# Unread products of a matrix of ones on TensorE at five points of the layers

**Trace summary.** The page is one execution under the profiler, slowest core; times in us unless marked ns, Lnnn a source line. Parts: engine busy times, 40 slices in busy tenths (PEclk is TensorE's granted clock), DMA queues, the critical chain, the costliest instruction groups (busy, mean ns, idle before and its releaser), DMA issues.

```text
span 447.7 us, 12884 instructions; the slowest of 8 cores (440.8 to 447.7 us)
## 1 busy us (share of the span) xinstructions
PE 414.5 (93%) x4639; PEld 315.5 (70%) x4639; DVE 345.3 (77%) x882; ACT 319.1 (71%) x608; POOL 224.1 (50%) x223
## 2 busy tenths in 40 slices
PE   7999999798999978799998999899998999998896
PEld 6755668465777746567867778688677677676776
DVE  4946574677989787779998998889877879789535
ACT  1667645565888857659788798788896787787764
POOL 0200300348586446766586485476655675664600
PEclk8999999989999998999999999989998999999989
DMA  7885440000002000004000120004000100000000
GB/s 179 247 247 154 153 149 0 1 1 1 9 9 96 3 0 2 14 1 143 1 3 15 34 110 4 5 9 143 2 1 8 43 4 2 1 2 3 3 0 19
DMA packets 20620, 20.40 MB, mean 46 GB/s; under 512 B 6735, under 2 KB 17742, under 8 KB 19790
## 3 DMA queue, kind: packets, MB, share of 16 engines
q1 hardware_dynamic: 20126, 19.25, 14.1%
q10 hardware_dynamic: 432, 0.33, 0.3%
HBM read 19.37 MB, written 0.20 MB: 44 GB/s over the span
## 4 chain that ended last, share of the span: by engine, by line
PE 43%; issue 22%; POOL 14%; DVE 13%; ACT 5%; DMA 1%; DVEq 0%; ACTq 0%; POOLq 0%
PE ps L761 8%; PE ps L547 6%; PE ps L915 6%; PE ps L663 5%; POOL arena L2261 4%; PE ps L890 4%; POOL arena L2282 4%; PE ps L854 3%; PE ps L687 2%; POOL arena L2274 2%; PE ps L640 2%; PE ps L941 2%; PE ps L971 2%; POOL arena L2291 1%; DMA ident<-const_eye 1%
## 5 line engine op out<-in xcount | busy, mean ns | idle before, releaser
L547 PE MATMUL ps<-ident,arena 128*128 128x128 f32 x475 | 78.1, 285 | 15.2 <-DVE arena L1972 7.6
L547 PEld LDWEIGHTS ps<-ident,arena 128*128 128x128 f32 x475 | 57.3, 146 | 39.5 <-issue 16.6
L761 PE MATMUL ps<-wqk,xa 128*128 128x512 f32 (+1 forms) x156 | 78.2, 619 | 1.4 <-issue 0.5
L915 PE MATMUL ps<-arena,wvo 128*128 128x128 f32 (+1 forms) x608 | 76.2, 279 | 0.9 <-ACT arena L1396 0.6
L915 PEld LDWEIGHTS ps<-arena,wvo 128*128 128x128 f32 x608 | 72.3, 195 | 2.5 <-ACT arena L1396 2.2
L2274 POOL TENSOR_TENSOR arena<-arena,small 128x512 f32<-128x512 f32 x34 | 35.5, 1044 | 66.1 <-DVE small L1898 66.0
L2267 POOL TENSOR_TENSOR arena<-arena 128x512 f32<-128x512 f32 x40 | 50.8, 1270 | 12.1 <-DVE arena L1866 12.1
L2291 POOL TENSOR_TENSOR arena<-arena,small 128x512 f32<-128x512 f32 (+1 forms) x38 | 36.3, 955 | 37.1 <-DVE small L1940 37.1
L2261 POOL TENSOR_TENSOR arena<-arena 128x512 f32<-128x512 f32 x34 | 43.3, 1274 | 23.0 <-DVE arena L1856 22.9
L2282 POOL TENSOR_TENSOR arena<-arena,small 128x512 f32<-128x512 f32 x40 | 41.8, 1045 | 4.9 <-DVE small L1898 4.1
L890 PE MATMUL ps<-arena 64*128 64x256 f32 (+1 forms) x304 | 39.8, 379 | 2.1 <-ACT arena L1371 0.9
(11 more groups left out here) (176 smaller groups left out, 803.1 us busy)
## 6 DMA issues: line engine op xcount, KB each, us to landing
wqk<-in_L_ffn_Wqkv SPq DMA_DIRECT2D x6, 1024.0 KB, 6.8
w1b<-in_L_ffn_W SPq DMA_DIRECT2D x6, 341.0 KB, 7.3
arena<-in_L_attn_x SPq DMA_DIRECT2D x4, 256.0 KB, 6.9
KT<-values_by_channel SPq DMA_DIRECT2D x2, 512.0 KB, 10.8
KT<-in_L_ffn_Wo SPq DMA_DIRECT2D x2, 512.0 KB, 9.3
arena<-values_by_channel SPq DMA_DIRECT2D x2, 512.0 KB, 6.6
arena<-in_L_ffn_Wo SPq DMA_DIRECT2D x2, 512.0 KB, 7.6
w2b<-in_L_ffn_W SPq DMA_DIRECT2D x12, 64.0 KB
```

What stands on the lines that cost most here:

```text
L547: return nc.tensor.transpose(o, i, ident[0:n, 0:n])
L761: return mm(o, tokens_in(e, 0)[:, c:], wqk[:, w:w + 512], start=True, stop=True)
L915: last = mm(op[:, c:].rearrange("p (w q) -> p w q", q=W), wvo[:, o:o + P], of_head(j), start=(h == FIRST_OUT and j == 0), stop=(h != FIRST ...
```

**Timings so far.**

| what | before |
|---|---|
| time, median of 3 runs | 449.66 us |
| profiled execution, its own time | 449.5 us |
| span of its slowest core (core 0) | 447.7 us |
| spans of all cores | 440.8 to 447.7 us |
| PE busy on core 0 | 414.5 us, 93% |
| DVE, ACT, POOL busy on core 0 | 345.3, 319.1, 224.1 us |
| chain that ended last | PE 43%, issue 22%, POOL 14%, DVE 13%, ACT 5% |

**Task.**

```python
def local(i, x):                                  # DEPTH = 6, DIM = 128
    x = attn_layer(shift_tokens(x), Wqkv[i], q_scale[i], k_scale[i], Wo[i]) + x
    x = ffn_layer(shift_tokens(x), ln_g[i], ln_b[i], W1[i], b1[i], W2[i], b2[i]) + x
    return x

def attn_layer(x, Wqkv, qs, ksc, Wo):
    q, k, v = split(x @ Wqkv)                     # 16 heads of 64
    q, k = rotary(l2norm(q) * qs), rotary(l2norm(k) * ksc)
    return local_attention(q, k, v) @ Wo          # softmax over 64 keys in a window of 32

def ffn_layer(x, g, bln, W1, b1, W2, b2):
    xn = (x - mean(x)) / sqrt(var(x) + 1e-05) * g + bln
    a, gate = split(xn @ W1 + b1)
    return a * gelu(gate) @ W2 + b2
```

**Modification.** A helper `kept_warm(e, k)` makes k unread products of the ones matrix (128x128 by 128x128, f32) into PSUM bank 5, after waits that keep this bank free of live data. It is called at five points of TensorE's list: with 12 products before `normed_by_channel(3)`, and with 5 products before `queries_by_channel(6, 0)`, `normed_by_channel(10)`, `normed_by_channel(13)` and `normed_by_channel(18)`.

```diff
+            def kept_warm(e, k):
+                need(pe, "a_pT0", e)
+                need(pe, "v_kk0", e + 1)
+                need(pe, "a_sqk0", e + 1)
+                need(pe, "a_xnT", e - 2)
+                unread(k, 5)
...
                 values(n - 1, 0)
                 scores(n - 1, 1)
+                if n == 5:
+                    kept_warm(4, 12)
+                if n == 12:
+                    kept_warm(11, 5)
+                if n == 15:
+                    kept_warm(14, 5)
                 normed_by_channel(n - 2)
...
                 gate(n - 2)
                 up(n - 2)
+                if n == 6:
+                    kept_warm(5, 5)
                 queries_by_channel(n, 0)
...
             probs_by_key(19, 0)
             values(19, 0)
+            kept_warm(19, 5)
             normed_by_channel(18)
             down(17, 1)
```

**Forecast.** The prediction took TensorE, busy 93% of the span, to bound the layers. Five falls saved 8.5 us, less 1.0 us for products, gave 442.2 us; one and a half falls left made it 444.7 us, range 441.2 to 449.2 us.

**Effect.** Change in run time: -1.0%.

The changed kernel takes 445.6 us (median of 4 runs, 445.35 to 446.31) against 449.71 us before (median of 4, 449.09 to 449.85): a ratio of 0.990 with a 95% interval of 0.9866 to 0.9934. It is faster, by 1.0%.

The account below looks back on a forecast made before the run.

Parts of the forecast that it names:

- main line: At the five points, full products fill TensorE's waits and prevent falls of its clock; predicted time 444.7 us.
- The price of one fall: Behind the last four points on core 0: four further falls explain 6.9 us against core 4, about 1.7 us each.
- The price of the products: At the five points: 0.2 us too long at n = 5, about 0.8 us at the last, 1.0 us in all.
- The falls that are left: On the slowest of eight cores: one and a half falls probably remain, giving 444.7 us instead of 442.2 us.
- The other side: Falls move to neighbouring waits on some core, which also pays the products: 450.7 us; slower by over 0.2% had chance 0.10.

**Why the prediction was right in its main line, and where it missed.**

**The cause.** The prediction said that the gain is the clock of TensorE: its waits for the normed tokens or queries at the five points are followed by a fall of the clock, a stretch at 1.2 instead of 2.4 GHz, and full products in these waits prevent it. That is what happened, and it is the main cause of the 4.1 us gained. All 22 falls behind the five points, over the eight cores, vanished. The layers became 2.4 us shorter in the mean of the cores (316.9 to 314.5 us) and 5.3 us on the slowest one (321.2 to 315.9 us). It is shown, not only argued: with the same instructions and waits but products of one column, the falls came back (22 of them again, spread differently) and the kernel took 450.5 us, as before the change (1.0018, 0.9994 to 1.0042). With the full products moved to just behind the waits it took 453.5 us. And over six profiled kernels the open wait at n = 5 was followed by a fall on 23 of 24 cores, the filled one on none of 24; at n = 12 it was 14 against none, at n = 15 11 against none. One sentence of the prediction went too far: that most of TensorE's idle time in the layers is followed by a fall. On core 0 it idled for 20.5 us there before the change, and the waits at the five points are 6.3 us of that.

**The price of one fall.** The prediction took 1.7 us for each of five, from 6.9 us of difference between the slowest and the fastest core over four falls. Two things were wrong in this step. The 6.9 us also held a pause of 1.49 us on core 0 at 242.81 us, put down to issue and not to the clock; it made its step 1.3 us longer (18.6 against 17.3 us). And a fall costs what the work behind it is worth on the path: 1.5 us at n = 12, 1.7 us at n = 15, 1.4 us at n = 6 and 1.7 us in the last step, but only 0.4 to 0.8 us at n = 5, where TensorE, when it is not slowed, reaches GpSimd's normed queries sooner and waits 0.52 us for them. With the twelve products at n = 5 left out, the step that holds n = 5 and 6 took 33.2 to 33.6 us with the fall and 32.8 us without, and the kernel 446.3 us against 445.6.

**The price of the products.** Forecast was 1.0 us: 0.2 us at n = 5 and 0.8 us at the last point. Measured are 0.1 us at n = 5 (32.9 us for the step, against 32.8 us with neither products nor fall) and 0.3 us at the last (14.3 against 14.0 us). There the wait for the tokens was only 0.27 us, but the next product waited 0.35 us for ScalarE anyway, and the unread products took up that wait as well. At n = 12 and 15 they are free, as forecast: 16.6 and 16.1 us with and without.

**The falls that are left.** The prediction left one and a half on the slowest core. The slowest one had one in the layers, near 391 us behind a wait of 0.79 us that had brought none before; that cost 1.6 us (17.6 against 16.0 us). What the prediction did not count is the stage before the layers. It varies by core, from 115.4 to 117.8 us in this profile. It took up to 122.8 us on one core with the twelve products at n = 5 left out, where the granted clock was 0.57 from 7 to 23 us and 0.51 from 93 to 100 us. The slowest core began the layers 1.3 us later than the slowest one before (117.8 against 116.5 us). So 5.3 us gained in the layers became 4.0 us in the span (447.7 to 443.7 us) and 4.1 us in the time.

**The sum.** It was forecast as 8.5 us for five falls less 1.0 us for the products less one and a half falls (2.5 us), 5.0 us in all; 4.1 us came. That it is so near is in part luck, for its terms miss in both directions. On core 0, for which it was made, the five falls less the products were worth 6.5 us and not 7.5 (the steps that hold them: 34.8 to 32.9 us, the second figure from cores 4 and 5, 18.1 to 16.6, 17.8 to 16.1 and 15.7 to 14.3). One fall of 1.6 us was left on the slowest core and not 2.5 us' worth. And two terms were not in it at all: the pause of 1.49 us is gone from core 0's old place, and the slowest core began its layers 1.3 us later. Core 0 itself gained 6.2 us. Its step with n = 5 and 6 has lost both falls and still takes 34.7 us against 34.8, since a pause of 1.50 us, again put down to issue, now stands there among the score products. That pause moved; it did not vanish.

**Which points matter.** The prediction weighed all five alike. Without the two groups at n = 12 and n = 15 the kernel took 448.8 us (0.9973, 0.9947 to 0.9999), so they carry most of the gain. Without those at n = 6 and at the last point it took 445.7 us (0.9925, 0.9897 to 0.9953), no slower than the whole change within what the runs can tell: only one core fell at n = 6 and none at the last point. That these two groups are worth their place is not shown.

**The other side.** The forecast's way to a slower kernel, falls that move to other waits, is real but small: two of eight cores had one new fall each, near 391 us, and one of them was the slowest.

**What to carry to other kernels.**

Where TensorE bounds a stage and waits (falls followed waits of 0.79 to 2.48 us here, and at the last point a run of shorter ones), compare the same group of products behind the wait with one elsewhere, on several cores. A length of 2.9 against 1.5 us is the clock, and it can cost more than the wait. Fill such a wait with unread products as large as those used here and as long as the wait; they cost 0 to 0.1 us there. But the saving is only what the next wait doesn't take back, so look for the engine that TensorE would run into. On several cores the time is that of the unluckiest one: count the falls over all cores, in more than one profile, and weigh a point by how many of them fall there.

**What the runs showed of the hardware.**

- Products of one column in the waits did not keep the clock, though the records show TensorE almost as busy. 24 records of 128x1 took 2.81 us, 24 of 128x128 took 2.92 us; behind the first the clock fell on all eight cores, behind the second on none.
- The same wait brings a fall on some cores and not on others: 1.11 to 1.12 us at n = 6 on all eight cores before, and a fall on four of them. On these four the wait began 17.1 us after the start of their fall near 168 us; on three cores that had this fall too and did not fall again it began 15.8 to 16.9 us after. The Trainium skill, in "TensorE: Matmul & The Clock Gate" (Part 1, "What's actually happening"), says that the window of the activity monitor is free-running and does not reset when a kernel starts, so that the point of a change depends on where in it the work lands. The spread over the cores here agrees with it. No run here moved the moment on purpose.
- The same section says that the measured clock events have two levels only, which are 1.2 and 2.4 GHz. The rows agree: the granted clock was 0.50 in every stretch read that lies wholly inside a fall (169 to 171, 292 to 294, 343 to 345 and 428 to 430 us on core 0 before) and 1.00 in those without one.
- A single core can pause for 0.4 to 1.8 us between products where no engine holds it up. Before the change this happened near 242 us on four cores (1.49 us on core 0). After it, it happened near 190 us on three, among the 64 score products (1.50 us on core 0, 0.94 us on core 1, 0.40 us on core 7), and with one-column products it took 1.76 us on core 0. The seven traces have fifteen such pauses in the layers, and each ended 1.3 to 1.5 us after the end of a 16 KB packet of the DMA queue of kind "instruction" (on core 0 after the change, the packet ended at 189.35 us and the pause at 190.89 us). So the supply of instructions is the likely cause, and a longer list moves the place. This is argued from the times; no run changed the supply.
